# One kernel, four edits: a rotation shared out differently, biases split on GpSimd, keys first, last sums by tile

## Chip, cores and metric

One core of one Trainium2 chip runs the whole program. The metric is the device time of one execution in microseconds (us); lower is better. Engines: TensorE (PE; PEld is its weight load), VectorE (DVE), ScalarE (ACT), GpSimd (POOL), and SyncE (SP), which here only issues DMAs.

## What is computed

Two residual blocks with a layer norm behind each, over 8 batches of 256 tokens with 128 channels.

```python
x = layernorm(x + attention_a(x))     # 16 heads of 8, one shared key/value head, biases, causal, rotary
x = layernorm(x + ffn(x))
# ffn: h = x + attention_b(rmsnorm(x) * g1)   16 query heads and 4 key/value heads of 64, causal
#      q = q*cos + neg_half(q)*sin  (same for k);  neg_half(x) = concat(-x2, x1)
#      h + moe(rmsnorm(h) * g2)               router to 8 experts, capacity 256 tokens, top 2
```

## The kernel before, in words

Tokens lie in 16 tiles of 128 (two tiles, t = 0 and 1, per batch). Every engine has its own hand-written instruction stream, tied to the others by semaphores; no planner reorders anything. The outer loop runs over steps s = -4 to 7 (`FIRST` is -4). In one step several batches are at work in different stages: stage PA (projection, first rotation and spreading of attention a) of batch s+4, MA (row maxima of its scores) and SA (scores, exp, values) of batch s+3, TA (its output and the layer norm) and PB (projection, second rotation, transposes of attention b) of batch s+2, MB (row maxima of attention b) of batch s+1, SB (its scores, exp, values) of batch s, TB (its output) of batch s-1. Steps -4, -3 and -2 have orders of their own (`step` for -4, `second_step`, `third_step`), as have the last two. PE writes its small results to a ring of four PSUM banks (`ps_r`); `fill` waits for a bank until the engine that read it four fills earlier has freed it, `filled` and `emptied` wait the other way. After the steps come 32 expert tiles in 16 groups, then gathers of the expert rows, sums, and the last layer norm (`FINAL`: tiles 0 to 9, 10 to 12, 13 to 15).

Places that the change touches:

- The second rotation, `rotate` on VectorE (L1543 to L1568), with `add_rotary` on GpSimd (L642 to L648). For each of six blocks per step (three per token tile: 512, 512 and 256 columns; the third also copies 256 value columns, L1563), VectorE multiplies the projection in PSUM by the cosines into `qkr` (L1564) and, crosswise, each half of every head by the sines into `prod` (L1566, L1567). GpSimd adds `prod` to `qkr` (L648). `prod` has two buffers, so rotation number n waits for the add of number n-2 (L1550). PE then transposes `qkr` (`turn_qk`, L1092) behind its own wait for the add. GpSimd copies the values (L715) after that.
- The opening biases, `split_biases` (L1626 to L1636): one cast, and three pairs of a subtraction and a cast of 280 columns, each waiting for the one before, on VectorE at the start of step -3. PE waits for all of it at L1112, ahead of everything in that step.
- `spread_a` on GpSimd (L619 to L632): after the first rotation (`rotate_a`) three operations spread the queries into `qz`, then three spread the keys into `kz`, then `kz_in` rises. PE transposes keys and queries (`turn_keys_a` L890, `turn_queries_a` L880); both wait for `kz_in`. In step -4 VectorE takes the turned keys from PSUM (`first_keys_a`, L1480, L1487) and ScalarE the turned queries (`turned_a`, L2085). The first row maxima of step -3 (`form_maxima_a`, L903, L913; reduced by VectorE at L1428) wait for all three banks.
- In step -1 VectorE reduces maxima of attention b (`maxima(s, 2, 6)`, L1705), then does the layer norm (`layernorm_a` L1521, its Newton steps L1400 to L1406) and `normed` (L1618, L1622), whose result PE transposes next (L775, name `bx`).
- The end: `add_outputs(3)` waits for the gathers of tiles 13, 14 and 15 together (L1928), adds them (L1930), and `statistics(3)` follows (L1937); `variance` and `layernorm` come next.

Of the kernel before, what the change touches and what calls it, by code (L numbers as in the profile page):

```python
# [27 lines left out]
ALU = mybir.AluOpType  # L28
# [3 lines left out]
P = 128  # L32
NB, T, C = 8, 256, 128
NT = T // P
NTILES = NB * NT
H = 16
DA = C // H
# [124 lines left out]
def consts():  # L162
# [12 lines left out]
    cb = np.concatenate([np.cos(ang), np.cos(ang)], -1)  # L175
    sb = np.concatenate([-np.sin(ang), np.sin(ang)], -1)
    rot = np.concatenate([x.transpose(1, 0, 2).reshape(P, -1) for x in (ca, sa, cb, sb)], 1)
# [45 lines left out]
def build(nc, x, Wq, bq, Wk, bk, Wv, bv, Wo, bo, g1, g2, wq, wk, wv, wo, router_w, router_b,  # L223
          w1, w2, w3, cf, cb, out):
    with ExitStack() as ctx:
# [15 lines left out]
        def sem(name):  # L241
            return ctx.enter_context(nc.semaphore(name))
# [164 lines left out]
        yg_even_odd = [sem("yg_even"), sem("yg_odd")]  # L407
        yg_last = [sem("yg_last0"), sem("yg_last1")]
        fin_in, fin_act = sem("fin_in"), sem("fin_act")
# [22 lines left out]
        hi_in = sem("hi_in")  # L432
        kz_in = sem("kz_in")
        blocks_zero = sem("blocks_zero")
        chain_k = sem("chain_k")
# [159 lines left out]
        def _(pool):  # L595
# [23 lines left out]
            def spread_a(n):  # L619

                pool.wait_ge(chain_k, n + 1)
                both = qkr_a[:, :, 0:QA].rearrange("p t (h d) -> p t h d", d=DA)
                high = hr[:, :, :].bitcast(F32).rearrange("p t (h d) -> p t h d", d=DA)
                nc.gpsimd.tensor_tensor(qz[:, :, :, 2 * DA:3 * DA], both[:, :, 0:H, :], high[:, :, 0:H, :],
                                        ALU.subtract)
                for i in range(2):
                    nc.gpsimd.tensor_copy(qz[:, :, :, DA * i:DA * (i + 1)], high[:, :, 0:H, :])
                places = kz[:, :, 0:P].rearrange("p t (a r) -> p t a r", a=4)
                one, hi_k = (x[:, :, H:, :].broadcast_to([P, NT, 4, DA]) for x in (both, high))
                for i in (0, 2):  # L630
                    nc.gpsimd.tensor_copy(places[:, :, :, DA * i:DA * (i + 1)], hi_k)
                nc.gpsimd.tensor_tensor(places[:, :, :, DA:2 * DA], one, hi_k, ALU.subtract).then_inc(kz_in, 1)  # L632

# [8 lines left out]
            def add_rotary(s, t):  # L642

                for i in range(3):
                    emptied(pool, s, f"p{t}{i}")
                    w = 512 if i < 2 else HKV * DB
                    part = qkr[:, t, 512 * i:512 * i + w]
                    nc.gpsimd.tensor_tensor(part, part, prod[:, (3 * t + i) % 2, 0:w], ALU.add).then_inc(add_in, 1)  # L648

# [44 lines left out]
            for s in range(FIRST, NB):  # L694
# [12 lines left out]
                if s == FIRST:  # L707
                    for z in range(2):
                        nc.gpsimd.memset(kdiag[z][:, :, :, :].bitcast(F32), 0.0).then_inc(zeroed, 1)
                    nc.gpsimd.memset(zeros, 0.0).then_inc(zx_in, 1)  # L710
                if "PB" in on:
                    pool.wait_ge(add_in, 6 * (s + 2) + 6)
                    if "SB" in on:
                        pool.wait_ge(full, RING.full(s, "sm1"))
                    nc.gpsimd.tensor_copy(vb[u][:, :, :, :].rearrange("p t k d -> p t (k d)"), qkr[:, :, QB:]) \  # L715
                        .then_inc(v_in, 1)
# [26 lines left out]
            for a in range(2):  # L743
                pool.wait_ge(ys_dma[a], 16 * ((NG + 1 - a) // 2))
            for part in range(2):
                for k in range(*GATHERS[2 + part]):
                    gather(k, 1, yg_last[part])


        @block.tensor  # L750
        def _(pe):
# [138 lines left out]
            def turn_keys_a(s):  # L890

                pe.wait_ge(kz_in, s + AHEAD["PA"] + 1)
                o = fill(s, "kT")
                for i, t in enumerate((0, 0, 1)):
                    mm = nc.tensor.transpose(o[:, P * i:P * (i + 1)], kz[:, t, 0:P], ident)
                mm.then_inc(full, 1)
# [210 lines left out]
            def second_step(s):  # L1107
# [3 lines left out]
                pe.wait_ge(wo_in, 16)  # L1111
                pe.wait_ge(bias_in, BIAS_OPS)  # L1112
                form_maxima_a(s, 0, 8)
                turn_maxima_a(s, 0)
                turn_input_a(s)
                form_maxima_a(s, 8, 12)
                project_a(s)
                turn_maxima_a(s, 1)
# [278 lines left out]
        def _(dve):  # L1397
# [145 lines left out]
            def rotate(s, t, lo, hi):  # L1543

                n = s + AHEAD["PB"]
                for i in range(lo, hi):
# [6 lines left out]
                    w, nh = (512, 8) if i < 2 else (HKV * DB, HKV)  # L1553
                    half = DB // 2

# [6 lines left out]
                    if i == 2:  # L1562
                        nc.vector.tensor_copy(qkr[:, t, QB:], ps_r[:, b, w:])  # L1563
                    nc.vector.tensor_tensor(heads(qkr[:, t, 512 * i:512 * i + w], 0, DB), heads(src, 0, DB),  # L1564
                                            tab(0, 0, DB), ALU.mult)
                    nc.vector.tensor_tensor(heads(m2, 0, half), heads(src, half, DB), tab(1, 0, half), ALU.mult)  # L1566
                    nc.vector.tensor_tensor(heads(m2, half, DB), heads(src, 0, half), tab(1, half, DB),  # L1567
                                            ALU.mult).then_inc(free[b], 1)  # L1568
# [56 lines left out]

            def split_biases():  # L1626

                dve.wait_ge(first_bias, 48)
                dve.wait_ge(late_bias, 32)
                nc.vector.tensor_copy(bias3[:, :], bias[:, :]).then_inc(bias_in, 1)  # L1630
                dve.wait_ge(bias_in, 2)
                for k, rows in enumerate((slice(RG, 2 * RG), slice(2 * RG, P), slice(2 * RG, P))):
                    nc.vector.tensor_tensor(bias[rows, :], bias[rows, :], bias3[rows, :], ALU.subtract).then_inc(bias_in, 1)
                    dve.wait_ge(bias_in, 2 * k + 3)
                    nc.vector.tensor_copy(bias3[rows, :], bias[rows, :]).then_inc(bias_in, 1)  # L1635
                    dve.wait_ge(bias_in, 2 * k + 4)  # L1636

            def second_step(s):

                split_biases()  # L1640
                maxima_a(s, 0, 12)
                rotate_a(s)
                first_keys_a(s)
                maxima_a(s + 1, 0, 8)
                rotate_a(s + 1)
                maxima_a(s + 1, 8, 12)
# [33 lines left out]
            def step(s):  # L1680
# [22 lines left out]
                if "TA" in on:  # L1703
                    residual_a(s)
                maxima(s, 2, 6)  # L1705
                own_maxima_a(s, 4, 6)
                if "TA" in on:
                    layernorm_a(s)
                if "PB" in on:
                    normed(n, x1_all[:, NT * n:NT * (n + 1), :])  # L1710
                own_maxima_a(s, 6, 7)
                if "TB" in on:
# [207 lines left out]
            def add_outputs(part):  # L1920
# [3 lines left out]
                if i == 0:  # L1924
                    for a in range(2):
                        dve.wait_ge(yg_even_odd[a], 16 * ((hi + 1 - a) // 2))
                else:
                    dve.wait_ge(yg_last[part - 2], 16 * (hi - lo))  # L1928
                for k in range(lo, hi):
# [4 lines left out]
            def statistics(part):  # L1934

                for k in range(*GATHERS[part]):
                    ins = V.bn_stats(fstat[:, k, :], z_all[:, k, :])  # L1937
                link(ins)
# [76 lines left out]
            layernorm(1)  # L2015
            add_outputs(3)
            statistics(3)
            variance(2)
# [364 lines left out]
```

## Time and profile before

| | us |
|---|---|
| median of 3 runs | 505.92 (505.67 to 510.81) |
| the profiled execution's own time | 507.95 |
| its span, first to last instruction | 506.1 |

Busy in the span: PE 434.0 us (86%), VectorE 366.9 (72%), ScalarE 233.3 (46%), GpSimd 166.1 (33%). The rows below come from the page and from queries on the same trace. In a row of the timeline the first number is the start, the second the time from there to the end of the (merged) instructions; a bracket tells how long the engine sat idle before, and what ended that. A row of the groups gives busy us and the mean ns of one instruction. The windows give busy time per engine in a stretch and the TensorE clock that was granted (1.00 is 2.4 GHz, 0.50 is 1.2 GHz).

### The profile page before, as it was taken

What the parts mean: (1) busy time and instruction counts of PE and PEld (TensorE: products, weight loads), DVE (VectorE), ACT (ScalarE), POOL (GpSimd) and SP (SyncE); (2) the same over time, 40 slices, a digit from 0 to 9 for tenths busy, and PEclk for the clock granted to TensorE, in tenths of its full rate; (3) what the DMA queues carried; (4) which work ended last, traced back from release to release, by engine and by line L of the source; (5) the groups of instructions that cost most, each with busy time, mean ns of one, the idle gap of its engine ahead of it and who ended that gap; (6) DMA issues with size and microseconds to landing.
All of it is one profiled execution on the core that took longest, in us unless ns stands there. A gap on an engine that the chain in (4) does not pass through costs nothing.

```text
span 506.1 us, 8720 instructions
## 1 busy us (share of the span) xinstructions
PE 434.0 (86%) x3133; PEld 255.5 (50%) x3133; DVE 366.9 (72%) x1022; ACT 233.3 (46%) x440; POOL 166.1 (33%) x210
## 2 busy tenths in 40 slices
PE   3667885999999999999999999989888988889930
PEld 1433544554455645655564656546444536566620
DVE  1757688867895897788679868847985646765785
ACT  1142633385376358527643852754253331544432
POOL 6113340330242042324122431403413566061541
PEclk9979799799999999999999999999999999999985
DMA  7600000000003002100300030030071145023223
GB/s 212 215 2 1 3 2 0 3 1 1 1 4 85 2 3 52 35 2 4 85 1 4 3 84 3 3 85 1 3 219 34 41 98 172 1 84 101 73 69 99
DMA packets 19048, 23.94 MB, mean 47 GB/s; under 512 B 2454, under 2 KB 15326, under 8 KB 18110
## 3 DMA queue, kind: packets, MB, share of 16 engines
q1 hardware_dynamic: 15260, 18.27, 13.4%
q0 software_dynamic: 1648, 4.07, 2.9%
q10 hardware_dynamic: 2098, 1.05, 0.8%
q8 instruction: 26, 0.43, 0.4%
q14 instruction: 16, 0.13, 0.1%
HBM read 16.79 MB, written 6.28 MB: 46 GB/s over the span
## 4 chain that ended last, share of the span: by engine, by line
PE 58%; DVE 19%; ACT 4%; DMA 4%; issue 3%; POOL 2%; SPq 0%; POOLq 0%; DVEq 0%
PE ps_r L1063 8%; PE ps_r L1088 6%; PE ps_r L936 5%; PE ps_st L1027 5%; PE ps_st L1340 4%; PE ps_r L1076 4%; PE ps_r L831 3%; PE ps_r L913 3%; ACT pt L2049 3%; PE ps_r L767 2%; DVE rmax L1428 2%; PE ps_r L1360 2%; PE ps_r L1042 2%; DVE qbuf L1579 2%; DVE rmax_a L1428 2%
## 5 line engine op out<-in xcount | busy, mean ns | idle before, releaser
L648 POOL TENSOR_TENSOR qkr<-qkr,prod 128x512 f32<-128x512 f32 (+1 forms) x48 | 52.5, 1098 | 156.4 <-DVE prod L1567 156.2
L1428 DVE TENSOR_REDUCE rmax_a<-ps_r 128x2 f32<-128x512 f32 (+1 forms) x96 | 62.0, 684 | 23.4 <-PE ps_r L913 23.3
L1428 DVE TENSOR_REDUCE rmax<-ps_r 128x2 f32<-128x512 f32 (+1 forms) x96 | 62.3, 683 | 18.8 <-PE ps_r L1042 14.3
L2049 ACT ACTIVATE pt<-ps_st 128x1024 f32<-128x1024 f32 x48 | 46.9, 1019 | 26.9 <-PE ps_st L1027 26.9
L684 POOL TENSOR_TENSOR oT<-pvb,oT 128x1024 f32<-128x1024 f32 x14 | 32.9, 2372 | 70.6 <-DMA oT<-inv_dram 70.6
L2040 ACT ACTIVATE pt<-ps_st 128x1024 f32<-128x1024 f32 x48 | 46.6, 1024 | 14.6 <-PE ps_st L815 14.4
L1063 PE MATMUL ps_r<-pt,vb 128*64 128x512 f32 x192 | 48.2, 608 | 0.8 <-ACT pt L2049 0.5
L2131 ACT ACTIVATE pvb<-ps_r 128x512 f32<-128x512 f32 x32 | 19.0, 596 | 64.2 <-PE ps_r L1063 63.9
L1027 PE MATMUL ps_st<-qbuf,kbuf 64*128 64x512 f32 x288 | 39.8, 408 | 0.0
L913 PE MATMUL ps_r<-kq_a 128*128 128x512 f32 x84 | 35.5, 475 | 4.6 <-DVE bias L1635 3.7
L767 PE MATMUL ps_r<-cbt 128*128 128x256 bf16 (+1 forms) x96 | 30.7, 319 | 0.0
L1027 PEld LDWEIGHTS ps_st<-qbuf,kbuf 64*128 64x128 f32 x288 | 25.2, 184 | 9.6 <-issue 5.4
L1564 DVE TENSOR_TENSOR qkr<-ps_r,cft 128x512 f32<-128x512 f32 (+1 forms) x48 | 28.4, 592 | 0.9 <-PE ps_r L1088 0.9
L1042 PE MATMUL ps_r<-kbuf,qbuf 128*128 128x512 f32 x64 | 27.6, 488 | 0.0
L936 PE MATMUL ps_r<-wob,oT 128*128 128x128 f32 x224 | 27.0, 276 | 0.3 <-issue 0.3
L831 PE MATMUL ps_r<-pt,va 128*32 128x512 f32 x192 | 24.8, 619 | 2.8 <-DVE kbuf L1584 2.1
L913 PEld LDWEIGHTS ps_r<-kq_a 128*128 128x128 f32 x84 | 16.2, 204 | 21.7 <-issue 11.5
L936 PEld LDWEIGHTS ps_r<-wob,oT 128*128 128x128 f32 x224 | 26.2, 192 | 1.1 <-issue 1.0
L1098 PE MATMUL ps_r<-cft,qkr 128*128 128x128 f32 x160 | 24.4, 293 | 2.3 <-DVE prod L1567 1.2
L1579 DVE TENSOR_TENSOR qbuf<-ps_r,qbuf 128x512 fp32r<-128x512 f32 x32 | 20.7, 685 | 6.3 <-ACT qbuf L2149 6.3
L657 POOL DMA_INDIRECT xs_dram<-x_all,sidx x14 | 13.9, 990 | 29.7 <-DVE sidx L1870 14.7
L677 POOL DMA_INDIRECT pt<-ys_dram,gidx x16 | 15.2, 952 | 23.1 <-DMA ys_dram<-qkr 16.1
(257 smaller groups left out, 903.0 us busy)
## 6 DMA issues: line engine op xcount, KB each, us to landing
oT<-inv_dram SPq DMA_DIRECT2D x14, 512.0 KB, 5.7
xs_dram<-pvb SPq DMA_DIRECT2D x1, 2048.0 KB
pt<-in_L_ffn_w SPq DMA_DIRECT2D x2, 1024.0 KB, 7.7
ys_dram<-qkr SPq DMA_DIRECT2D x14, 128.0 KB, 1.8
qkr<-xs_dram POOLq DMA_DIRECT2D x4, 256.0 KB, 6.4
x_all<-in_L_attn_x ACTq DMA_DIRECT2D x1, 896.0 KB, 6.2
pvb<-xs_dram POOLq DMA_DIRECT2D x3, 256.0 KB, 4.5
out<-x_all SPq DMA_DIRECT2D x1, 640.0 KB, 3.9
```

The costliest lines, as they stand in the source:

```text
L648: nc.gpsimd.tensor_tensor(part, part, prod[:, (3 * t + i) % 2, 0:w], ALU.add).then_inc(add_in, 1)
L684: ins = nc.gpsimd.tensor_tensor(oT[:, k], pvb[(s - 1) % 2][:, k, :, :].rearrange("p t (g c) -> p t g c", g=G), oT[:, k], ALU.mult)
L767: nc.tensor.matmul(o[:, :, P * (i >= 4):], ident_b, qmask.unsqueeze(1).broadcast_to([P, heads, P]), start=True, stop=False, skip_group_che ...
L831: mm = nc.tensor.matmul(o[RG * a:RG * (a + 1), :], va[n % 2][:, kt, :], pt_a(kind)[:, 4 * a:4 * a + 4, :], start=i == 0, stop=i == len(blo ...
L913: nc.tensor.matmul(o, q, k, start=True, stop=True).then_inc(full, 1)
L936: mm = nc.tensor.matmul(o[:, 0:C], of, wob[:, j, :], start=j == 0, stop=j == H // 2 - 1)
L1027: mm = nc.tensor.matmul(o[2 * half + b], k, q, start=False, stop=ql, tile_position=(DB * b, 0))
L1042: mm = nc.tensor.matmul(o, qhi[1 - u][:, i - 4, P:], kdiag[1 - u][:, i % 2, :, :], start=False, stop=True, skip_group_check=True)
L1063: mm = nc.tensor.matmul(o[DB * b:DB * (b + 1), :], vb[s % 2][:, kt, hk, :], pt_b(kind)[:, G * hk:G * (hk + 1), :], start=j == 0, stop=j == ...
L1428: nc.vector.tensor_reduce(heads_of(i), ps_r[:, b, :].rearrange("p (h k) -> p h k", h=4 if i < 4 else 2), AX.X, ALU.max).then_inc(free[b], 1)
L2040: nc.scalar.activation(pt_a(kind)[:, 8 * half:8 * half + 8, :], ps_st[:, c % 2, :, :].rearrange("p b (h t) -> p (b h) t", h=4), ACT.Exp, s ...
L2049: nc.scalar.activation(pt_b(kind)[:, 8 * half:8 * half + 8, :], ps_st[:, c % 2, :, :].rearrange("p b (h t) -> p (b h) t", h=4), ACT.Exp, s ...
```

## The change

Four edits, some 90 lines. Second rotation: the constant table of sines swaps its signs, VectorE multiplies whole blocks by it in one instruction, and GpSimd adds with the halves exchanged, in two instructions where it had one. Biases: the same seven operations, moved to GpSimd, behind its work and memsets of step -4; PE's wait moves from the head of step -3 to just ahead of its projection. Spreading: for batches 0 and 1 the keys go first, with a semaphore of their own (`keys_in`), and PE's key transposes wait for that. In step -1 only, VectorE does two of its four maxima of attention b after the layer norm and not before. At the end each of the last three gathers has its own semaphore; tiles 13 and 14 are summed and their statistics taken first, then tile 15.

```diff
-    sb = np.concatenate([-np.sin(ang), np.sin(ang)], -1)
+    sb = np.concatenate([np.sin(ang), -np.sin(ang)], -1)
 def spread_a(n):
+                def spread_keys(done):
+                    for i in (0, 2):
+                        nc.gpsimd.tensor_copy(places[:, :, :, DA * i:DA * (i + 1)], hi_k)
+                    nc.gpsimd.tensor_tensor(places[:, :, :, DA:2 * DA], one, hi_k, ALU.subtract).then_inc(done, 1)
+                if n < 2:
+                    spread_keys(keys_in)
...
+                if n < 2:
+                    ins.then_inc(kz_in, 1)
+                else:
+                    spread_keys(kz_in)
+            def split_biases():            # the seven operations as before, on nc.gpsimd
...
 def add_rotary(s, t):
-                    part = qkr[:, t, 512 * i:512 * i + w]
-                    nc.gpsimd.tensor_tensor(part, part, prod[:, (3 * t + i) % 2, 0:w], ALU.add).then_inc(add_in, 1)
+                    part, turned = (x.rearrange("p (h a d) -> p h a d", a=2, d=DB // 2) for x in
+                                    (qkr[:, t, 512 * i:512 * i + w], prod[:, (3 * t + i) % 2, 0:w]))
+                    for a in range(2):
+                        ins = nc.gpsimd.tensor_tensor(part[:, :, a], part[:, :, a], turned[:, :, 1 - a], ALU.add)
+                    ins.then_inc(add_in, 1)
 gpsimd, step FIRST
                     nc.gpsimd.memset(zeros, 0.0).then_inc(zx_in, 1)
+                    split_biases()
 gpsimd, end
+            for i, k in enumerate(range(*GATHERS[3])):
+                gather(k, 1, yg_final[i])
 tensor, turn_keys_a
-                pe.wait_ge(kz_in, s + AHEAD["PA"] + 1)
+                if s < FIRST + 2:
+                    pe.wait_ge(keys_in, s + AHEAD["PA"] + 1)
+                else:
+                    pe.wait_ge(kz_in, s + AHEAD["PA"] + 1)
 tensor, second_step
-                pe.wait_ge(bias_in, BIAS_OPS)
                 form_maxima_a(s, 0, 8)
                 turn_maxima_a(s, 0)
                 turn_input_a(s)
                 form_maxima_a(s, 8, 12)
+                pe.wait_ge(bias_in, BIAS_OPS)
                 project_a(s)
 vector, rotate
-                    nc.vector.tensor_tensor(heads(m2, 0, half), heads(src, half, DB), tab(1, 0, half), ALU.mult)
-                    nc.vector.tensor_tensor(heads(m2, half, DB), heads(src, 0, half), tab(1, half, DB),
+                    nc.vector.tensor_tensor(heads(m2, 0, DB), heads(src, 0, DB), tab(1, 0, DB),
                                             ALU.mult).then_inc(free[b], 1)
 vector, second_step
-                split_biases()
 vector, step
-                maxima(s, 2, 6)
+                early = s == FIRST + 3
+                maxima(s, 2, 4 if early else 6)
                 own_maxima_a(s, 4, 6)
                 if "TA" in on:
                     layernorm_a(s)
                 if "PB" in on:
                     normed(n, x1_all[:, NT * n:NT * (n + 1), :])
+                if early:
+                    maxima(s, 4, 6)
 vector, end
-            add_outputs(3)
-            statistics(3)
+            last_outputs(13, 15)           # per tile: wait for its own gather, add; then statistics
+            last_outputs(15, 16)
```

## Rows read from the trace of the kernel before

**Rows 1.** The page: PE in 40 slices, busy tenths.
```profile
PE   3667885999999999999999999989888988889930
```

**Rows 2.** The timeline of the opening, 10 to 26 us: start, us, engine, line.
```profile
12.06 0.41 POOL L631 COPY kz<-hr 128x64 f32<-128x64 f32 x2
12.44 0.32 POOL L632 TENSOR_TENSOR kz<-qkr_a,hr 128x64 f32<-128x64 f32 x1
...
12.81 0.90 PE L895 MATMUL ps_r<-cft,kz 128*128 128x128 f32 x3 [3.95 <-POOL kz L632]
...
13.75 2.26 DVE L1487 CAST kq_a<-ps_r 25x384 fp32r<-25x384 f32 x4 [3.11 <-PE ps_r L895]
14.47 0.53 POOL L710 MEMSET pvb<- 128x512 f32 x1
...
15.45 0.60 ACT L2085 ACTIVATE kq_a<-ps_r 128x512 fp32r<-128x512 f32 x1 [0.26 <-PE ps_r L886]
...
19.13 3.91 PE L913 MATMUL ps_r<-kq_a 128*128 128x512 f32 x8 [3.71 <-DVE bias L1635]
...
23.74 4.90 SPq L544 DMA_DIRECT2D kq_a<-nega  x2
...
25.73 0.30 PE L872 MATMUL ps_r<-bias,ones 128*128 128x288 bf16 x1
```

**Rows 3.** Groups by line and shape, VectorE and GpSimd: busy us, mean ns of one.
```profile
L1564 DVE TENSOR_TENSOR qkr<-ps_r,cft 128x512 f32<-128x512 f32 x32 | 21.8, 681 | 0.9 <-PE ps_r L1088 0.9
...
L1566 DVE TENSOR_TENSOR prod<-ps_r,cft 128x256 f32<-128x256 f32 x32 | 13.2, 412 | 0.0
...
L648 POOL TENSOR_TENSOR qkr<-qkr,prod 128x512 f32<-128x512 f32 x32 | 40.8, 1281 | 133.0 <-DVE prod L1567 133.0
...
L648 POOL TENSOR_TENSOR qkr<-qkr,prod 128x256 f32<-128x256 f32 x16 | 11.7, 732 | 23.5 <-DVE prod L1567 23.3
...
L624 POOL TENSOR_TENSOR flat<-qkr_a,hr 128x256 f32<-128x256 f32 x8 | 5.8, 726 | 41.6 <-DVE hr L1478 41.6
```

**Rows 4.** The timeline of step 2, 277 to 281 us.
```profile
277.87 0.68 DVE L1564 TENSOR_TENSOR qkr<-ps_r,cft 128x512 f32<-128x512 f32 x1
278.04 2.54 POOL L648 TENSOR_TENSOR qkr<-qkr,prod 128x512 f32<-128x512 f32 x2 [1.94 <-DVE prod L1567]
278.47 0.41 DVE L1566 TENSOR_TENSOR prod<-ps_r,cft 128x256 f32<-128x256 f32 x1
...
279.74 0.43 DVE L1563 COPY qkr<-ps_r 128x256 f32<-128x256 f32 x1 [0.52 <-PE ps_r L1088]
```

**Rows 5.** The line L648: who waited for it, us and times.
```profile
  DVE qkr L1563: 0.6, 3
```

**Rows 6.** The timeline of step -1, 84 to 89 us.
```profile
84.39 0.21 ACT L2071 ACTIVATE root_a_r<-root_a_ln 128x4 f32<-128x4 f32 x1
85.89 0.15 DVE L1400 TENSOR_TENSOR root_a_a<-root_a_r 128x4 f32<-128x4 f32 x1
...
88.24 0.69 PE L775 MATMUL ps_r<-cft,xn 128*128 128x128 f32 x2 [4.05 <-DVE xn L1622]
```

**Rows 7.** Windows of step -1: us, busy per engine (instructions), granted clock, DMA.
```profile
88.20:94.00 5.80, 5.76 (x32) 3.39 (x32) 4.06 (x9) 0.38 (x1) 1.01 (x1) 0.50 0.01 3
```

**Rows 8.** The chain that ended last: six projections in steps -1 and 2.
```profile
90.24 2.56 PE ps_r L1088 x6
...
275.86 1.41 PE ps_r L1088 x6
```

**Rows 9.** The chain at the end, 494 us on: start, us, what.
```profile
494.07 0.94 POOL pt L677
...
495.32 4.09 DMA pt<-ys_dram,gidx
...
499.43 0.89 DVE x_all L1930 x3
...
500.34 0.69 DVE kz L1937 x3
```

More of the change, by code:

```diff
@@ L407, in build @@
         yg_even_odd = [sem("yg_even"), sem("yg_odd")]
-        yg_last = [sem("yg_last0"), sem("yg_last1")]
+        yg_three = sem("yg_three")
+        yg_final = [sem("yg_final0"), sem("yg_final1"), sem("yg_final2")]
         fin_in, fin_act = sem("fin_in"), sem("fin_act")
@@ L433, in build @@
         kz_in = sem("kz_in")
+        keys_in = sem("keys_in")
         blocks_zero = sem("blocks_zero")
@@ L623, in spread_a @@
                 high = hr[:, :, :].bitcast(F32).rearrange("p t (h d) -> p t h d", d=DA)
+                places = kz[:, :, 0:P].rearrange("p t (a r) -> p t a r", a=4)
+                one, hi_k = (x[:, :, H:, :].broadcast_to([P, NT, 4, DA]) for x in (both, high))
+                def spread_keys(done):
[4 more added lines that the diff above has]
+                    spread_keys(keys_in)
                 nc.gpsimd.tensor_tensor(qz[:, :, :, 2 * DA:3 * DA], both[:, :, 0:H, :], high[:, :, 0:H, :],
@@ L626, in spread_a @@
                 for i in range(2):
[L627 to L632, printed above, removed]
+                    ins = nc.gpsimd.tensor_copy(qz[:, :, :, DA * i:DA * (i + 1)], high[:, :, 0:H, :])
+                if n < 2:
[3 more added lines that the diff above has]
+            def split_biases():
+                pool.wait_ge(first_bias, 48)
+                pool.wait_ge(late_bias, 32)
+                nc.gpsimd.tensor_copy(bias3[:, :], bias[:, :]).then_inc(bias_in, 1)
+                pool.wait_ge(bias_in, 2)
+                for k, rows in enumerate((slice(RG, 2 * RG), slice(2 * RG, P), slice(2 * RG, P))):
+                    nc.gpsimd.tensor_tensor(bias[rows, :], bias[rows, :], bias3[rows, :], ALU.subtract).then_inc(bias_in, 1)
+                    pool.wait_ge(bias_in, 2 * k + 3)
+                    nc.gpsimd.tensor_copy(bias3[rows, :], bias[rows, :]).then_inc(bias_in, 1)
+                    pool.wait_ge(bias_in, 2 * k + 4)
             def split_weights():
@@ L744, in _ @@
                 pool.wait_ge(ys_dma[a], 16 * ((NG + 1 - a) // 2))
-            for part in range(2):
-                for k in range(*GATHERS[2 + part]):
-                    gather(k, 1, yg_last[part])
+            for k in range(*GATHERS[2]):
+                gather(k, 1, yg_three)
+            for i, k in enumerate(range(*GATHERS[3])):
+                gather(k, 1, yg_final[i])
         @block.tensor
@@ L1624, in normed @@
                 ins.then_inc(xn_in, 1)
[L1626 to L1636, printed above, removed]
             def second_step(s):
-                split_biases()
                 maxima_a(s, 0, 12)
@@ L1927, in add_outputs @@
                 else:
-                    dve.wait_ge(yg_last[part - 2], 16 * (hi - lo))
+                    dve.wait_ge(yg_three, 16 * (hi - lo))
                 for k in range(lo, hi):
@@ L1936, in statistics, with last_outputs @@
                 for k in range(*GATHERS[part]):
+                    ins = V.bn_stats(fstat[:, k, :], z_all[:, k, :])
+                link(ins)
+            def last_outputs(first, end):
+                lo = GATHERS[3][0]
+                for k in range(first, end):
+                    dve.wait_ge(yg_final[k - lo], 16)
+                    ins = V.scalar_tensor_tensor(z_all[:, k, :], yg[1][:, k - PASSES[1][0], :], wy[:, k:k + 1],
+                                                 z_all[:, k, :], ALU.mult, ALU.add)
+                link(ins)
+                for k in range(first, end):
                     ins = V.bn_stats(fstat[:, k, :], z_all[:, k, :])
```

1 line of the change is left out of this document (removed).

## The prediction, made before the result was known

> **What bounds the kernel.** I read the page first. Its slices show PE at nine tenths or more from the ninth slice (about 100 us) through most of the middle, and less in the first eight and in the last two [rows 1]. So in the middle an edit is worth something only where PE waits, and the opening and the end are chains of latency, where each microsecond taken off a link should count in full. Then I read the timeline of the opening, the groups by shape for prices, one middle step, step -1, and the end of the chain. The reader is to see in each which wait ends last, not who is busy.
>
> **Opening.** PE's first row maxima start at 19.13 us, after 3.71 us of idle time that VectorE's last bias cast ended [rows 2]. The bias work is the only thing late there: the keys were taken from PSUM by 13.75 + 2.26 = 16.01 us, the queries by 15.45 + 0.60 = 16.05 [rows 2]. With the wait moved, the maxima could start at 16.05 plus a fifth of a microsecond, so 2.9 us earlier. Keys first adds to this. GpSimd's three key operations run from 12.06 to 12.44 + 0.32 = 12.76, 0.70 us, and PE starts the key transposes at 12.81 behind them [rows 2]. The six operations together keep their length, so the queries are ready at 12.8 as before, but the keys are ready 1.3 us before, and PE's 0.90 us of key transposes lies in GpSimd's shadow. PE begins on the queries at about 12.85 and not at 13.5; ScalarE's second copy then ends at 15.4, and VectorE's key copies, now from about 12.4, at 14.7. Maxima start at 15.4 + 0.2 = 15.6: **3.5 us** off 19.13.
>
> What could take the place of the wait? The biases now follow GpSimd's last memset, which ends at 14.47 + 0.53 = 15.0 [rows 2]. No row shows them there. A two-input operation of 256 columns takes 726 to 732 ns and one of 512 takes 1281, which is 0.18 plus 2.15 ns a column [rows 3]: 280 columns are 0.78 us. From above, all seven operations cost that, and 0.1 us for each wait: 6.2 us. From below they take what VectorE needs now, from 16.01 to just before 19.13, some 2.8 us. As four of the seven have one input only, I take the middle, 4.5 us; done at 19.5, at 21.2 by the upper bound. PE wants them at its projection, now 25.73 [rows 2], less 3.5 = 22.2. The cover is 2.7 us, 1.0 at the upper bound; each microsecond beyond it would be paid in full. Behind the biases on GpSimd's queue stands only the spreading of batch 1, over 5 us later.
>
> Here a rule of the Trainium skill speaks against the move. Row first: the add of 512 costs GpSimd 1281 ns where VectorE's multiply of the same size takes 681 [rows 3]. The page GPSIMD Engine Reference, section Engine selection, puts elementwise work on VectorE and calls GpSimd about two times slower for two inputs; by it alone the biases would grow from some 2.8 us to 5.6, and end at 20.6. The rule holds in price, and it does not touch the sum while the cover stands.
>
> The moved maxima also bring the copy of the negated row maxima (SP, 23.74 [rows 2]) to about 20.2, behind the zero fill on the same queue. It is wanted when the scores start, near 24.2. I cost this at nothing and keep 0 to 1.5 us for the range. From 15.6 on the links up to step -2 are the same as before, and I carry the 3.5 us whole.
>
> **Second rotation.** Per block VectorE drops two instructions of 412 ns and gains one of 681 [rows 3]. In the queue they overlap by 0.08 us: the multiply at 277.87 is followed at 278.47 [rows 4], so one of 512 takes 0.60 us of the queue, and one of 256 takes 0.412 - 0.08 = 0.33. 0.66 becomes 0.60, 0.06 us a block; I take the same or a little more for the third blocks. Over 48 blocks this is 3 us of VectorE. GpSimd pays two half adds for one: from above 2 x 732 = 1464 against 1281, so 0.18 us more [rows 3]; for the 256-column block as much again. Does the exchange of halves (runs of 32 elements) cost more? The operation that spreads queries writes runs of 8 and still takes 726 ns, where the contiguous one takes 732 [rows 3]. I take 1.45. 48 x 0.18 = 8.6 us on an engine whose busy share is a third.
>
> Of these two numbers little reaches the end. Only VectorE ever waited for the adds, three times, 0.6 us in all [rows 5]. In the middle the first add of a tile starts at 278.04 and the third rotation at 279.74, held by PE [rows 4]: 1.70 us for an add of 1.45. So the add stays hidden, VectorE's chain behind the third rotation becomes 0.07 shorter, and sometimes PE gets its bank 0.06 sooner: 0.05 to 0.15 us in each of the seven middle steps. In the three places of [rows 5] an add is on the path: minus 0.06, plus 0.17, minus 0.07 each, about nothing. Sum: **0.5 us** gained, bounds 0 gained (the adds eat it all) and 1.5.
>
> **Step -1.** The root is ready at 84.39 + 0.21 = 84.60, but VectorE starts Newton at 85.89, after four reductions; two of them (0.6 us each) now go behind. Newton starts at about 84.75, the transpose at 88.24 moves by the same **1.15 us** [rows 6]. The two late reductions run while PE and ScalarE transpose and copy, and their banks are wanted only for the next maxima and the first projection, so I lose nothing there.
>
> **End.** The last gather lands at 499.4; then three sums take 0.89 us and three statistics 0.69 [rows 9]. Tile 14's gather starts at 494.07, 1.25 us before tile 15's, which takes 4.09 us [rows 9]; with the same delay it lands at 498.2. Two sums and two statistics fit before 499.4. One third of 1.58 us stays: 1.05 less 0.1 for a second chain link, **0.95 us**. If tile 14 landed with tile 15, nothing.
>
> **Sum.** 3.5 + 0.5 + 1.15 + 0.95 = 6.1 us. The profiled execution's own time is 507.95 (span 506.1 and 1.85 around it); it becomes 501.85. The median of the runs lies 2.03 below it, so I forecast 505.92 - 6.1 = 499.8.
>
> **Rivals.**
> (a) The clock takes part. After the 4.05 us in which PE waited for step -1's layer norm, it runs at 0.50 from 88.20 to 94.00 [rows 7]: six projections take 2.56 us there and 1.41 at full clock [rows 8]. A ratio of 0.55 makes such a stretch of 5.8 us worth 2.6. All of PE's gaps in the opening move. If such a stretch vanishes, and VectorE binds for a little of it: 499.8 - 2.4 = 497.4. For it speaks that two gaps become shorter (3.7 to under 1 us, and 4.05 to 2.9) [rows 2, 6]. The page TensorE: Matmul & The Clock Gate, section What's actually happening, says "the default state is throttled, and activity releases the throttle"; by that rule shorter gaps can only help, and it would come out at this rival's time. The trace agrees that the low clock follows a gap.
> (b) The reverse: a gap of 2.9 us is still long, and a shifted stretch falls on more PE work: 499.8 + 2.4 = 502.2. Nothing in the rows tells (a) from (b).
> (c) The opening's gain is given back in part, by the row-maxima copy behind the zero fill: 501.3. Against it: the copy has 4 us.
> (d) Tile 14 lands too late: 500.7.
> (e) Slower. GpSimd pays for the exchange. If a pair of half adds takes c, the third rotation waits c - 1.65 us in each of eight steps. This eats the whole gain from c = 2.4 us, 1.9 times today's add; at 3.2 it costs 12.4 us and gives 512.7. Against it stands the 726 ns row [rows 3].
> (f) The moves do nothing, because another wait of equal length stands behind each: 505. Against: the ends of all other inputs of the first maxima are at 16.05 at the latest.
>
> **Numbers.** My forecast 0.50 (its own range 498.3 to 501.2), (a) 0.15, (b) 0.14, (c) 0.08, (d) 0.07, (e) 0.04, (f) 0.02. Faster by over 1% (which is about what a measurement can tell from no change) means under 500.86: most of the forecast, all of (a), half of (d): 0.65. Slower: (e), 0.04. The rest, 0.31, is within 1%. The range runs from (a) to beyond (b): 496.8 to 503.2, leaving out (e), (f) and some tails.
>
> **What would show it.** First maxima (L913) at 15.6 and not 19.13, with PE's idle time before them ended by ScalarE; GpSimd's biases done before 20 and PE's projection with no wait for them; half adds of 730 ns and no PE wait for them; step -1's transpose 1.15 us closer to the root; at the end one sum and one statistic after the last landing. It is wrong if half adds take much over 730 ns, if GpSimd ends the wait at PE's projection, or if the granted clock's slow stretches in the first 100 us have another total length.

## The result, and the profile after

| | before | after |
|---|---|---|
| median, 20 runs each, taken together | 508.82 us | 504.52 us |
| lowest to highest | 505.67 to 514.38 | 499.89 to 508.31 |
| profiled execution: own time, span | 507.95, 506.1 | 506.86, 505.1 |
| VectorE, GpSimd busy | 366.9, 166.1 | 361.9, 176.2 |

The ratio is 0.991 (95% interval 0.9886 to 0.9935, 3.3 to 5.8 us): the change takes 4.3 us off by the medians, where 6.1 were forecast, and the 504.5 lies above the range. The ratio leaves out runs over 1.5% above the fastest of their kernel (four of the 20 of after), the medians do not. Two things missed. The level of the kernel before was read from three runs, 505.92, and twenty give 508.82. And the difference came out 1.8 us short.

The page of after, PE and its granted clock (40 slices), beside the clock of before below it:

```profile
PE   3767777899999999999999999899888978989930
PEclk9989897999999999999999999999979999799985
```
```profile
PEclk9979799799999999999999999999999999999985
```

Three of the first ten slices are low in both, less deep in after (8, 8, 7 for 7, 7, 7). But two late slices, the 30th and the 35th, are low in after and not in before.

The opening after, its timeline (against [rows 2]):

```profile
11.52 0.91 PE L926 MATMUL ps_r<-cft,kz 128*128 128x128 f32 x3 [2.66 <-POOL kz L632]
...
12.88 1.97 PE L914 MATMUL ps_r<-cft,flat 128*128 128x128 f32 x8 [0.46 <-POOL flat L639]
...
14.89 0.60 ACT L2116 ACTIVATE kq_a<-ps_r 128x512 fp32r<-128x512 f32 x1 [0.26 <-PE ps_r L914]
...
15.03 0.41 POOL L649 CAST bias<-qkr 128x280 bf16<-128x280 f32 x1
...
15.88 4.14 PE L944 MATMUL ps_r<-kq_a 128*128 128x512 f32 x8 [1.02 <-ACT kq_a L2116]
...
18.83 0.41 POOL L654 CAST bias<-qkr 64x280 bf16<-64x280 f32 x1
...
20.56 4.78 SPq L546 DMA_DIRECT2D kq_a<-nega  x2
...
22.42 0.30 PE L900 MATMUL ps_r<-bias,ones 128*128 128x288 bf16 x1
```

The maxima start 3.25 us earlier, behind ScalarE's copy and no longer behind the biases. These end at 18.83 + 0.41 = 19.24 on GpSimd, and PE takes them at 22.42 without a wait.

GpSimd's half sums by shape, and who waited for them (against [rows 3, 5]):

```profile
L673 POOL TENSOR_TENSOR qkr<-qkr,prod 128x256 f32<-128x256 f32 x64 | 44.9, 731 | 128.1 <-DVE prod L1596 128.1
L673 POOL TENSOR_TENSOR qkr<-qkr,prod 128x128 f32<-128x128 f32 x32 | 13.9, 457 | 20.7 <-DVE prod L1596 20.3
```
```profile
  DVE qkr L1593: 1.2, 3
```

A pair of half sums costs 2 x 731 = 1462 ns, the exchange nothing. VectorE waits in the same three places, 1.2 us and not 0.6.

Step -1 after (against [rows 6]), and the end (against [rows 9]: the chain, its columns start, us, what):

```profile
80.02 0.20 ACT L2102 ACTIVATE root_a_r<-root_a_ln 128x4 f32<-128x4 f32 x1
80.32 0.15 DVE L1431 TENSOR_TENSOR root_a_a<-root_a_r 128x4 f32<-128x4 f32 x1
...
82.67 0.69 PE L803 MATMUL ps_r<-cft,xn 128*128 128x128 f32 x2 [2.85 <-DVE xn L1651]
```
```profile
493.41 4.95 DMA pt<-ys_dram,gidx
...
498.38 0.36 DVE x_all L1964
...
498.77 0.50 DVE kz L1968 x2
...
499.29 0.36 DVE x_all L1964
...
499.68 0.30 DVE kz L1968
```

From root to transpose it is 82.67 - 80.02 = 2.65 us, where it was 3.85: 1.2 gained. At the end tile 14's rows need 4.95 us from their gather's start to landing. They come at 498.36, while the layer norm of the tiles before ended at 496.99 + 0.60 = 497.59, so two sums and three statistics stand behind this landing, and the end gains 0.4 us in this execution.

**Where the time went in this execution.** I matched the 3133 matmuls of the two traces one by one and read how far each of after lies ahead (times are those of before). It is 3.3 us after the opening, 4.4 at 80 us, 5.6 at step -1's transpose, 6.1 at 375 us; then 3.65 from 382 on, 3.15 from 420 and 0.62 from 440. The first and the last of these three losses, 2.5 us each, are clock. The windows of after (us, busy per engine with instructions, granted clock, DMA) and the same windows of before:

```profile
0.00:95.00 95.00, 66.42 (x389) 38.14 (x390) 65.23 (x155) 33.34 (x64) 36.09 (x74) 0.93 0.19 58
371.90:378.80 6.90, 6.90 (x38) 3.43 (x38) 1.75 (x7) 2.77 (x4) 2.20 (x1) 0.51 0.49 103
...
430.00:436.80 6.80, 6.80 (x32) 4.57 (x31) 4.03 (x17) 3.22 (x5) 0.00 (x0) 0.50 0.00 0
```
```profile
0.00:95.00 95.00, 64.11 (x361) 38.27 (x362) 62.96 (x160) 30.59 (x59) 28.81 (x55) 0.87 0.19 58
371.90:378.80 6.90, 5.02 (x30) 2.14 (x28) 6.04 (x18) 2.56 (x5) 0.00 (x0) 1.00 0.59 165
430.00:436.80 6.80, 4.64 (x27) 3.04 (x26) 4.74 (x24) 4.72 (x10) 0.00 (x0) 1.00 0.00 0
```

The middle one, 0.5 us, is a transfer: TensorE waits for token rows read back from DRAM, 1.01 us in before (first) and 1.51 in after.

```profile
420.44 0.44 PE L1315 MATMUL ps_r<-cft,qkr 128*128 128x128 f32 x2 [1.01 <-DMA qkr<-xs_dram]
```
```profile
417.28 0.44 PE L1346 MATMUL ps_r<-cft,qkr 128*128 128x128 f32 x2 [1.51 <-DMA qkr<-xs_dram]
```

The start of the experts in both timelines, after first:

```profile
428.96 0.41 PE L980 MATMUL ps_r<-cft,xf 128*128 128x128 f32 x2 [1.41 <-DVE xf L2025]
...
430.81 3.76 PE L1371 MATMUL ps_st<-pt,qkr 128*128 x4
```
```profile
432.08 0.41 PE L949 MATMUL ps_r<-cft,xf 128*128 128x128 f32 x2 [1.39 <-DVE xf L1994]
...
433.52 1.96 PE L1340 MATMUL ps_st<-pt,qkr 128*128 x4
```

The gap before is the same, 1.4 us; the same four expert matmuls then take 3.76 us in one execution and 1.96 in the other. So either this is luck of the execution, or the change calls it forth.

### The profile page after: what moved, and what is told of

It reads as the page before. It is cut to its first block, busy times and chain, and to the rows that moved or that the text cites. A ratio compares the mean times of both kernels' runs of the same rounds, so it can differ in the third digit from the quotient of the medians.

```text
span 505.1 us, 8720 instructions
## 1 busy us (share of the span) xinstructions
PE 436.8 (86%) x3133; PEld 256.4 (51%) x3133; DVE 361.9 (72%) x967; ACT 233.1 (46%) x440; POOL 176.2 (35%) x265
## 4 chain that ended last, share of the span: by engine, by line
PE 57%; DVE 18%; DMA 7%; ACT 5%; issue 3%; POOL 2%; SPq 0%; POOLq 0%; DVEq 0%
PE ps_r L1094 8%; PE ps_r L1119 6%; PE ps_st L1058 5%; PE ps_r L967 5%; PE ps_r L1107 4%; PE ps_st L1371 3%; PE ps_r L944 3%; PE ps_r L859 3%; DMA pt<-ys_dram,gidx 3%; PE ps_r L795 3%; ACT pt L2080 2%; PE ps_r L1073 2%; DVE qbuf L1608 2%; DVE rmax L1459 2%; DVE rmax_a L1459 2%
## 5 line engine op out<-in xcount | busy, mean ns | idle before, releaser
L673 POOL TENSOR_TENSOR qkr<-qkr,prod 128x256 f32<-128x256 f32 (+1 forms) x96 | 58.7, 640 | 148.8 <-DVE prod L1596 148.4
L1058 PE MATMUL ps_st<-qbuf,kbuf 64*128 64x512 f32 x288 | 41.1, 419 | 0.0
L1596 DVE TENSOR_TENSOR prod<-ps_r,cft 128x512 f32<-128x512 f32 (+1 forms) x48 | 28.5, 593 | 0.0
L1129 PE MATMUL ps_r<-cft,qkr 128*128 128x128 f32 x160 | 23.1, 279 | 2.6 <-DVE prod L1596 1.2
```

The source lines that it names most:

```text
L673: ins = nc.gpsimd.tensor_tensor(part[:, :, a], part[:, :, a], turned[:, :, 1 - a], ALU.add)
L1058: mm = nc.tensor.matmul(o[2 * half + b], k, q, start=False, stop=ql, tile_position=(DB * b, 0))
```

## The experiments

Theory 1: the edits are worth the sum of their local gains, 3.3 + 1.2 + 0.5 + 0.4 = 5.4 us, and what else differs is where TensorE's clock falls, which varies by execution. Theory 2: a part of the change gives time back further on. All medians stand here; the lowest is given too, because a run with less half clock tends to be shorter. Before was run again beside each of three groups of kernels, 63 times in all: 508.83 us beside the only_ kernels, 508.51 beside the next four, 509.22 beside the last four.

| kernel | median | lowest | runs | ratio to before run beside it, 95% |
|---|---|---|---|---|
| only_opening | 506.12 | 504.13 | 11 | 0.994 (0.991 to 0.998) |
| only_rotation | 507.87 | 505.75 | 10 | 1.000 (0.996 to 1.004) |
| only_step | 509.99 | 505.13 | 10 | 1.003 (0.998 to 1.007) |
| only_end | 509.87 | 506.21 | 10 | 1.004 (1.000 to 1.008) |
| before_warm | 503.03 | 502.36 | 6 | 0.989 (0.985 to 0.994) |
| after_warm | 498.54 | 497.51 | 6 | 0.980 (0.976 to 0.985) |
| after_hold | 504.42 | 500.25 | 12 | 0.992 (0.988 to 0.996) |
| after_warm_hold | 498.30 | 497.00 | 6 | 0.981 (0.976 to 0.986) |
| warm_opening | 499.90 | 499.02 | 6 | 0.983 (0.979 to 0.987) |
| warm_rotation | 503.28 | 501.87 | 6 | 0.990 (0.985 to 0.995) |
| warm_step | 503.93 | 501.89 | 10 | 0.990 (0.986 to 0.994) |
| warm_end | 502.58 | 501.97 | 6 | 0.988 (0.984 to 0.992) |

### Each edit alone

only_opening takes the hunks of split_biases, spread_keys and keys_in and leaves the rest as before:

```diff
-                pe.wait_ge(bias_in, BIAS_OPS)
                 form_maxima_a(s, 0, 8)
...
                 form_maxima_a(s, 8, 12)
+                pe.wait_ge(bias_in, BIAS_OPS)
```

> The kernel before with two edits alone: the opening biases are split by GpSimd, and the keys are spread ahead of the queries. Theory 1 (each edit gives a local gain, and the gains add): the rows' maxima (VectorE, `kq_b`) start at 15.9 us instead of 19.13, the spread of keys ends near 11.5, and every later point of the opening lies 3.2 us earlier; the time falls by 3.3 us, less or more only by what TensorE's clock does later. Theory 2 (a part of the change gives time back further on): if this part is the one that gives back, the 3.2 us are there at 25 us and gone by the end with no stretch of low clock to account for it.

Measured: the matched matmuls lie 3.27 us ahead at the maxima, and from 39 us on only 2.0 to 2.2. TensorE's clock explains the loss: before ran low from 29.1 to 35.9, this one from 27.0 to 37.2. Its windows:

```profile
27.20:37.00 9.80, 8.89 (x48) 4.71 (x49) 4.70 (x8) 4.00 (x7) 0.57 (x2) 0.50 0.01 3
```

At 410 us it is still 2.2 ahead. Then the wait for the token rows costs 0.7 more than in before (1.69 for 1.01 us), and two low stretches, 419.5 to 422.9 and 433.2 to 440.0, cost the rest: 4.8 us in all are lost against the trace of before. The median says 2.7 us faster.

only_rotation takes the sines' sign, the one multiply, and the half sums:

```diff
-                    part = qkr[:, t, 512 * i:512 * i + w]
-                    nc.gpsimd.tensor_tensor(part, part, prod[:, (3 * t + i) % 2, 0:w], ALU.add).then_inc(add_in, 1)
+                    for a in range(2):
+                        ins = nc.gpsimd.tensor_tensor(part[:, :, a], part[:, :, a], turned[:, :, 1 - a], ALU.add)
+                    ins.then_inc(add_in, 1)
```

> The kernel before with the second rotation's edit alone: one VectorE instruction for the sines, the halves' sums on GpSimd. Theory 1: GpSimd's half sums take 726 ns, VectorE's busy time falls by about 5 us and GpSimd's rises by about 8, and the points from step 0 to step 6 drift earlier by 0.5 us in all; nothing measurable in the time. Theory 2 (the GpSimd sums hold up VectorE's later use of the rotated tile, or the projection): the same points drift later by 1 us or more, and the time is 1 to 3 us above before.

Measured: half sums at a median of 725 ns (both widths together), and GpSimd's busy time goes from 166.1 to 173.0. VectorE's falls from 366.9 to 365.4, 1.5 us and not the 5 expected: most of the 5.0 that after saves is the biases, now on GpSimd (only_opening has 363.3, 3.6 less). The matched matmuls go from 1.23 us behind at 65 us (low clock in the opening) to 0.40 behind at 326: 0.8 gained. After that 0.4 goes again in step 6, by 368 us. The net is 0.5, theory 1.

only_step:

```diff
-                maxima(s, 2, 6)
+                early = s == FIRST + 3
+                maxima(s, 2, 4 if early else 6)
...
+                if early:
+                    maxima(s, 4, 6)
```

> The kernel before with the reordered step before the first alone (the fourth slice's VectorE product moved ahead, so that the transposes come earlier). Theory 1: the idle gap of TensorE ahead of the transposes falls from 4.05 to 2.85 us, the transposes come 1.2 us earlier, and the clock falls there all the same; 1.2 us off the time. Theory 2 (the six projections still run at the low clock, so that the gain is given back in the low stretch): the transposes are 1.2 us earlier but the end of the six projections is not.

(The words in brackets don't fit this edit. It is the diff above: in step -1 two of VectorE's four maxima go behind the layer norm.)

Its timeline at the transposes:

```profile
88.22 0.56 PE L775 MATMUL ps_r<-cft,xn 128*128 128x128 f32 x2 [2.86 <-DVE xn L1622]
```

The gap is 2.86 us as forecast, and the matched matmuls go from 1.20 behind to 0.02 ahead across it: 1.2 us in place, and some more behind it, since the low clock ended at 91.8 here. The time shows none of it (1.003). Against the trace of before this execution loses 5 us: 1.1 by the wait for the token rows (2.13 us here), the rest by low stretches at 378.5 to 382.0, at 422.9 and at 436.6.

only_end is the tail's part:

```diff
-            add_outputs(3)
-            statistics(3)
+            last_outputs(13, 15)
+            last_outputs(15, 16)
```

> The kernel before with the last sums taken by tile alone. Theory 1 (the forecast's 0.95 us): from the start of the last gather to the end of the last layer norm 7.3 us instead of 8.24. Theory 2 (tile 14's gather lands as late as tile 15's, since the output transfer of 640 KB shares the queues' engines with both): 7.9 us, so 0.4 us, and the last VectorE statistics and sums stand one behind the other after 4.5 us or more of waiting for a transfer.

From the last gather's start to the end of the span: 505.56 - 495.46 = 10.10 us, where before has 506.11 - 495.32 = 10.79 and after 505.06 - 494.65 = 10.41. So 0.7 here and 0.4 in after, where the forecast has 0.95, while the time says 1 us slower, within its own spread. But this stretch differs from execution to execution by as much. In the eight traces that lack this edit (before, before_warm, and those with another edit alone) it is 10.38 to 11.06 us, mean 10.81; in the four that have it and no held transfer 9.86 (after_warm), 9.88 (warm_end), 10.10 and 10.41, mean 10.06. So the edit is worth about 0.75 us, and 0.95 in the two traces in which VectorE took tile 14's sum without a wait.

What follows: each edit does in place what it should, but the medians don't resolve gains of 0.4 to 1.2 us: their intervals are some 2 us to either side, and only_step and only_end come out 1 us above before. Two things hide the gains. One is the wait for the token rows at 420 us, which goes from 0.08 to 2.13 us over the seven traces without added matmuls, whatever the edit. The other is the clock. The low stretch somewhere in 430 to 440 us is in all four of these traces, and in after, but not in the one trace of before, so these traces don't tell whether the change calls it forth. The mean granted clock of each run (over its whole span, the idle end included) says a little more: 0.961 over the 63 runs of before, 0.957 over the 20 of after. That is 3 us more at half clock for after, with a standard error of 1.5, so it may be chance. A straight line through these 83 runs gives 0.27 us of time for each us at half clock, and after 5.0 us (give or take 0.7) below before at the same clock. By this estimate the clock takes some 0.8 us from the change.

### The clock held up

46 matmuls whose results nobody reads, in eight places where PE idles (the expectation below says 36 in seven):

```diff
+            def warm(s, name, count):
+                b, f = RING.bank(s, name), RING.freed(s, name)
+                if f > 0:
+                    pe.wait_ge(free[b], f)
+                for _ in range(count):
+                    nc.tensor.matmul(ps_r[:, b, :], ident_b, cbt[:, 0:512], start=True, stop=True)
...
+                    if s == FIRST + 3:
+                        warm(s, "bx", 10)
                     pe.wait_ge(xn_in, s + AHEAD["PB"] + 1)
```

> The kernel before with 36 added 128x512 matmuls whose result nobody reads, in seven places in front of which TensorE idles 1 to 4 us (steps -3, -2, -1, 6, the last step, the start of the experts), so that it isn't idle there. Theory 1 (the wide spread of the times and the part of the difference that isn't in the edits come from where TensorE's clock falls after these gaps): fewer and later stretches at half clock than the four to seven seen so far, a mean granted clock of 0.97 or more in every run, a standard deviation of the times of 1.2 us or less instead of 2.3, and a median of 503 to 505 us, 4 to 6 below before. Theory 2 (the clock falls for reasons that gaps of TensorE don't set): the clock stays at 0.96, and the time is that of before or up to 3 us more, since the added matmuls stand in the way.

> The changed kernel with the same added matmuls in the same seven places. With the clock's falls taken out of both, the difference of this kernel to before_warm is what the four edits themselves are worth. Theory 1 (sum of the local gains read from the traces: 3.3 + 1.2 + 0.5 + 0.4): 5.4 us below before_warm, about 498.5 us. Theory 2 (the edits give time back further on, beyond the clock): 3.5 us or less below before_warm.

The clock row of before_warm's page, its window up to 480 us, and its step -1:

```profile
PEclk9999999999999999999999999999999999999975
```
```profile
0.00:480.00 480.00, 437.92 (x3176) 254.13 (x3177) 351.26 (x952) 228.52 (x427) 160.88 (x204) 1.00 0.17 46
```
```profile
81.66 2.10 PE L777 MATMUL ps_r<-cbt 128*128 128x512 bf16 x9
85.43 0.44 PE L783 MATMUL ps_r<-cft,xn 128*128 128x128 f32 x2 [1.67 <-DVE xn L1642]
...
86.80 0.50 PE L1096 MATMUL ps_r<-w_hi,xb_hi 128*128 128x512 f32 x1 [0.23 <-DVE xb_lo L1560]
```

Not one low stretch before TensorE's last matmul, although the opening's gap of 3.7 us, where nothing was added, is as long as in before. The six projections run from 86.80 to 88.47, 1.67 us, where they took 2.56 at half clock [rows 8]. The median falls by 5.5 us (508.51 to 503.03), and the runs lie within 2.0 us of one another, where those of before spread over 7.4. The expectation's first theory holds, with its numbers. The mean clock over the runs is 0.980 for 0.961, which is 20 us less at half clock; at the 0.27 us estimated above this is 5.4 us, the whole gain. In the profiled execution the wait for the token rows is also gone, 1.0 us; that is not the clock, and whether the added matmuls do it is not shown.

With the clock held in both, the change is worth 503.03 - 498.54 = 4.5 us by medians, 4.85 by the lowest. That lies between the two theories' numbers (5.4, and 3.5 or less). after_warm's profiled execution has one low stretch left, at 60.3 to 63.7, behind a gap of 0.99 us:

```profile
60.30:63.70 3.40, 3.40 (x9) 2.60 (x9) 2.96 (x6) 0.00 (x0) 0.57 (x1) 0.50 0.01 2
```

There the matched matmuls lose 1.3 us (from 3.6 ahead to 2.3), and the last one is 4.0 ahead. Without it they would be 5.3 ahead, where theory 1 has 5.0, since its last 0.4 comes behind the matmuls; that it falls there in most runs of after_warm is not shown, since only one was profiled.

### Each edit alone on the held clock

> before_warm (the kernel before with the added matmuls in TensorE's long gaps, 503.0 us) with the opening's two edits. Theory 1 (the edits' gains are local and add, and with the gaps filled the clock no longer blurs them): 499.8 us, 3.3 below before_warm. Theory 2 (the opening's gain isn't kept): 501 us or more.

> before_warm with the second rotation's edit. Theory 1: 502.5 us, 0.5 below before_warm, as the drift of 0.5 us over steps 0 to 6 in the traces. Theory 2 (GpSimd's sums cost elsewhere): 503.5 or more.

> before_warm with the reordered step before the first. Theory 1: 501.8 us, 1.2 below before_warm. Theory 2 (in before_warm the added matmuls take the place of the idle gap, 10 of them at 0.2 us, so that the step's gain is still the whole 1.2 us in place, but something behind it, such as VectorE's maxima that were moved behind, takes part of it back): 502.3 or more.

> before_warm with the last sums by tile. Theory 1 (the forecast's term): 502.1 us, 0.95 below before_warm. Theory 2 (what the traces of after and of only_end show, 0.4 to 0.7 us between the last gather's start and the end): 502.5 us.

Each is before_warm with the hunks of its namesake above. Against before_warm's median and lowest: warm_opening 3.1 and 3.3 us faster; warm_end 0.45 and 0.4; warm_rotation 0.25 slower and 0.5 faster; warm_step 0.9 slower and 0.5 faster. before_warm was run beside a before that was 0.7 us faster (508.51 to 509.22), so a few tenths are not to be read from these.

warm_opening agrees with theory 1. warm_end's 0.45 us is nearer to the smaller of its two sizes, 0.4 to 0.7, but the 0.7 us between the two befores leaves room for the 0.95 too. By medians warm_rotation and warm_step fall to theory 2; their clocks say otherwise. warm_step's ten runs have mean clocks from 0.969 to 0.982. The three at 0.981 or more took 501.89, 501.96 and 502.41, mean 502.09, and the five such runs of before_warm 502.87: 0.8 us faster. warm_rotation's three at 0.982 took 501.87 to 502.32, mean 502.04, also 0.8 faster. These are few runs, chosen by their clock, so the sizes are rough. The others were at half clock for longer; why, is seen in the two profiled executions alone. warm_rotation's (508.36 us, the slowest of its runs) has four low stretches and a wait for the token rows of 2.13 us where before_warm has none; its last matmul is 5.6 us behind before_warm's. warm_step's has two low stretches; the second:

```profile
363.60:367.00 3.40, 3.40 (x33) 2.45 (x32) 2.42 (x6) 2.03 (x5) 0.78 (x2) 0.50 0.96 310
```

By the lowest runs the four sum to 3.3 + 0.5 + 0.5 + 0.4 = 4.7 us, and the whole change is 4.85, as if the edits add. By the medians they sum to 3.1 - 0.25 - 0.9 + 0.45 = 2.4, and the whole is 4.5. So that the edits add rests on the lowest runs and on the matched matmuls, in which each gain stands where it should; the medians don't show it. They show no sign either that one edit gives another's gain back.

### The output transfer held back

Two things differ from after here: SyncE's first output transfer waits for the last gather, and VectorE takes sum and statistics of tiles 13 and 14 one by one and no longer as a pair, which adds a link to its chain.

```diff
                 sp.wait_ge(fin_act, i + 1)
+                if i == 0:
+                    sp.wait_ge(yg_final[2], 16)
...
-            last_outputs(13, 15)
+            last_outputs(13, 14)
+            last_outputs(14, 15)
```

> The changed kernel, in which SyncE holds the first output transfer (640 KB) back until the last gather has landed, and the last sums are taken one tile at a time for all of the last three. Theory 1 (the output transfer runs beside the last two gathers and makes them late, so tile 14's rows come 5 us after their issue, and two tiles' statistics stand one behind the other at the end): the last two gathers land 2.5 to 3.5 us after their issue, the last layer norm ends 1 to 2 us earlier relative to the last gather's start, and the whole is 0.5 to 1.5 us faster than the changed kernel. Theory 2 (the gathers are late by themselves, and the output transfer then comes late instead): the gathers land as before, the output's own landing after the last layer norm grows, and the whole is 1 to 3 us slower than the changed kernel.

> Both of the above on the changed kernel: the added matmuls and the held output transfer. If both theories 1 hold, 497 to 498 us, below both kernels of this case by 7 and 11 us, with a spread of the times about half of theirs; if only the clock's part holds, as after_warm or 1 to 3 us more.

The last sums of after_hold, VectorE's timeline:

```profile
494.73 0.60 DVE L1993 TENSOR_SCALAR x_all<-x_all,kz 128x128 f32<-128x128 f32 x2
495.24 0.34 DVE L1966 SCALAR_TENSOR_TENSOR x_all<-pt,kz,x_all 128x128 f32<-128x128 f32 x1
...
495.95 0.35 DVE L1966 SCALAR_TENSOR_TENSOR x_all<-pt,kz,x_all 128x128 f32<-128x128 f32 x1
...
496.66 0.35 DVE L1966 SCALAR_TENSOR_TENSOR x_all<-pt,kz,x_all 128x128 f32<-128x128 f32 x1
```

No sum waits for a transfer any more. The transfers in windows at the start of tile 14's gather and of tile 15's (KB each, where given, and at the end the us from issue to landing), first of after, then of after_hold:

```profile
pt<-ys_dram,gidx POOLq DMA_INDIRECT x1, 5.0
...
pt<-ys_dram,gidx POOLq DMA_INDIRECT x1, 4.3
```
```profile
pt<-ys_dram,gidx POOLq DMA_INDIRECT x1, 3.0
```

5.0 and 4.3 us become 3.0 and 3.0 (both windows of after_hold give the one row). So it is the 640 KB output transfer that made the gathers late. In the trace of before it was issued at 494.57, behind tile 14's gather, which took 3.8 us; in that of after at 493.24, just ahead of that gather. This order does not come with the end's edit: the transfer is also ahead in only_opening and only_step, which lack it, and behind in after_warm, which has the whole change. And the time is the same, 504.42 and 504.52: with the rows in time VectorE works without a pause behind the layer norm of the tiles before, and the last gather's start to the end is 10.21 us, where after had 10.41. Theory 1 is right on the transfer and wrong on its price of 0.5 to 1.5 us. With the held clock it is likewise, 498.30 and 498.54. There the stretch is even shorter without the hold, 9.86 us (after_warm) for 10.05 (after_warm_hold), as tile 14's rows came in time anyway and its sum is paired with tile 13's.

after_warm and after_warm_hold beat both kernels of this case: 498.5 and 498.3, by 10 us against the 508.5 of the before run beside them, and by 6 against the 504.5 of after.

## Why the prediction was wrong

**The level.** This is the step that failed most. The forecast took 505.92, the median of three runs, as what before takes; the twenty have 508.82 and a spread of 8.7 us. This alone is 2.9 of the 4.7 us by which 499.8 missed, and more than the 1.3 us by which 504.5 lies above the range. The prediction had the warning in its own numbers: three runs from 505.67 to 510.81, a profiled one 2 us above the median, and half clock in the first 95 us.

**The clock.** The sum puts the clock at nothing; rivals (a) and (b) price one stretch at 2.4 us, but as a property of the kernel, one outcome for all its runs. In fact it differs from run to run: the mean granted clock of the 63 runs of before goes from 0.945 to 0.971. (a) happened in part: in the first 95 us the clock is 0.93 and not 0.87, and 1.1 us of the 4.4 at 80 us come from there. The prediction's last sign of being wrong, another total of slow stretches in the first 100 us, was thus there (13.6 us for 23.9), and it made the trace faster. Then the clock fell at 372 and at 430 us, where the prediction had placed nothing. The 6.1 us by which after leads at 375 us equal my sum only by chance: 3.3 + 1.2 + 0.5 of edits, and 1.1 of luck. (a) also held that shorter gaps can only help the clock. The runs don't bear it out: after's mean clock is 0.957 and before's 0.961. If that difference is real, it accounts for 0.8 of the missing 1.8 us.

**Opening, 3.5.** Right in mechanism, 3.25 in the trace and 3.1 to 3.3 on the held clock. The biases cost GpSimd 15.03 to 19.24 = 4.2 us (4.5 said), and the cover held with 3.2 us to spare. PE starts 0.39 us behind ScalarE's copy, where I allowed 0.2. Rival (c), the copy of the row maxima, did not show.

**Second rotation, 0.5.** 731 ns a half sum for 726 to 732 said; 0.8 gained over the middle steps and 0.4 lost in step 6; 0.5 by the lowest runs. Rival (e) is out. The 3 us that VectorE was to save are 1.5, and its waits for the adds, where the prediction had about no change, grew from 0.6 to 1.2 us.

**Step -1, 1.15.** 1.2 in place. 0.5 by the lowest runs and 0.8 at equal clocks; whether the rest is lost behind or is within the noise stays open.

**End, 0.95.** Of the four terms this is the one that was too large: 0.4 in the trace of after, about 0.75 over all traces. The step that failed is that tile 14 has "the same delay" as tile 15, 4.1 us. It has no fixed delay: 3.8 us in before, 4.6 in only_end, 4.95 in after, by where the 640 KB output transfer falls beside it. So rival (d) was half true in after. I had not looked at what shares the transfer engines at that point. Where the rows came in time and the sums were paired (after_warm, warm_end), the whole 0.95 was there.

Sum of what the edits gave: 3.2 + 0.5 + 0.5 to 1.2 + 0.4 to 0.95 = 4.6 to 5.9 us, against 4.3 measured (3.3 to 5.8) and 4.5 to 4.85 with the held clock. So the terms were about right in size, and 0.2 to 1.5 us too large together. How the missing 1.8 us of the difference divides between them, the clock and the scatter of twenty runs stays open.

## What to carry to other kernels

Where TensorE's clock falls in some executions and not in others, and a wait for a transfer goes from 0 to 2 us, a single trace, or three runs, gives neither the level nor a difference of 1%: match instruction by instruction for the local gains, and look at where each trace runs at half clock, and what each wait for a transfer took, before any cause is named. A gain or a delay seen in one pair of traces (at the end 0.4 us of after against before) can be another in the next pair (1.2 of after_warm against before_warm). Idle matmuls in the gaps are then worth a try before the next microsecond of latency (5.5 us here, more than the whole change), and they also make a test bench on which small edits can be told apart; but they have to be placed anew when the gaps move. A transfer that comes sooner is worth only what the engine behind it has free.

## What the runs showed of the hardware

- A gap of 1.4 us ahead of the same instructions was followed by half clock in one execution (0.50 from 430.0 to 436.8) and by full clock in another (1.00); behind a gap of 0.99 us the clock fell once as well (0.50 from 60.3 to 63.7).
- With 46 matmuls of 128x512 bf16 (nine of them 2.10 us) in the gaps the clock stood at 1.00 for 480 us, through gaps of 3.7 us at 15 us and of 1.67 us in step -1.
- The same read of token rows kept TensorE waiting from 0.08 to 2.13 us in seven traces without added matmuls.
- A gather of one tile beside a 640 KB output transfer took 5.0 and 4.3 us from issue to landing; with the transfer held back, 3.0.
- GpSimd's two-input sum on operands whose halves are exchanged (runs of 32 elements) costs what a contiguous one costs: 731 to 732 ns for 256 columns; one of 128 columns takes 457.
